# Quantisation helpers of a two-layer transformer step: joint small operations, halved convolution weights, earlier patch loads, and row scaling on ScalarE

### What is the reference?

```python
def act_quant(x):
    scale = 127.0 / jnp.clip(jnp.max(jnp.abs(x), axis=-1, keepdims=True), 1e-05)
    return jnp.clip(jnp.round(x * scale), -128, 127) / scale
...
h = bit_linear(x, w1)                       # act_quant(x), ternary w1
h = depthwise_conv1d(h.transpose(0, 2, 1), conv_w, conv_b)
h = h.transpose(0, 2, 1)
h = jax.nn.silu(h)
return bit_linear(h, w2)                    # act_quant(h), ternary w2
...
tokens = jnp.einsum('bnf,df->bnd', patches, w) + b
...
h = h + _L0_attn_ref(_layernorm(h, axis=-1), ...)
h = h + _L0_ffn_ref(_layernorm(h, axis=-1), ...)
h = h + _L1_attn_ref(_layernorm(h, axis=-1), ...)
h = h + _L1_ffn_ref(_layernorm(h, axis=-1), ...)
```

### Which lines change?

The step sizes, inverses, result scales and diagonals of the two quantisations, nine small VectorE operations in a step, become four that each do both, placed ahead of the convolution taps. The scaling of the normed rows (the multiply, and the add of the rounding constant) moves from VectorE to ScalarE, where it stands just ahead of the tanh. The convolution's weights and bias are halved once by a new VectorE operation, so the tanh needs no scale of its own and the constants of the second quantisation become those of the first. The reduction x_max moves ahead of one scaling of the hidden values. Patch pairs 2 and 3 are loaded as soon as pairs 0 and 1 have landed, ahead of several weights, and the later ones two at a time.

```diff
+        q_inv, q_out = qs[:, 0:4:2, :], qs[:, 1:4:2, :]
...
@@ -400,6 +401,9 @@
                 sp.dma_start(dst[:], a[name]).then_inc(attn0_w_in, 16)
             sp.dma_start(v_bias[:], a["bv0"].partition_broadcast(T)).then_inc(attn0_w_in, 16)
             sp.dma_start(v_bias1[:], a["bv1"]).then_inc(attn0_w_in, 16)
+            sp.wait_ge(patches_in, 32)
+            load_patches(2)
+            load_patches(3)
             sp.wait_ge(clears_done, 6)
             sp.dma_start(wo0[0:DH, :], a["wo0"]).then_inc(attn0_w_in, 16)
             sp.dma_start(wo0[DH:DH + 1, :], a["bo0"].unsqueeze(0)).then_inc(attn0_w_in, 16)
@@ -409,9 +413,11 @@
             sp.dma_start(rows[ROWS:ROWS + 1, :], a["zero_row"]).then_inc(zero_row_in, 16)
             for n in range(2, PAIRS):
 
-                sp.wait_ge(patches_in, 16 * n)
+                if n % 2 == 0 and n > 2:
+                    sp.wait_ge(patches_in, 16 * n)
+                    load_patches(n)
+                    load_patches(n + 1)
                 sp.wait_ge(text_in, 16 * n)
-                load_patches(n)
...
@@ -830,6 +836,8 @@
                 bank = HIDDEN_BANKS[g]
                 act.wait_ge(BK[bank], read_after(order, bank, f"hidden{g}", p))
                 wait(act, F["z_made"], p)
+                if p == 0:
+                    act.wait_ge(F["conv_halved"], 1)
                 for j in range(j0, j1):
                     act.activation(chunk(yc, j), chunk(hs, j), ACT.Identity, bias=conv[:, 3, j:j + 1],
                                    scale=conv[:, 1, j:j + 1]).then_inc(F["conv_mid"], 1)
...
+            def x_scale(p):
+
+                act.wait_ge(F["scaling_chain"], 3 * p + 2)
+                for b in range(2):
+                    ins = act.activation(x2[:, b, :], x2[:, b, :], ACT.Identity, bias=cf[0:T, CF.at("rounding")][:, 0:1],
+                                         scale=qs[:, 0, b:b + 1])
+                ins.then_inc(F["x_scaled"], 1)
+
             def tanh(p):
 
                 wait(act, F["z_int"], p)
                 if p < LAST:
                     act.wait_ge(F["conv_added"], 2 * (p + 1))
-                    act.activation(flat(z), flat(yc), ACT.Tanh, scale=0.5).then_inc(F["tanh_made"], 1)
+                    act.activation(flat(z), flat(yc), ACT.Tanh).then_inc(F["tanh_made"], 1)
                 else:
...
@@ -925,6 +940,8 @@
                     round_down(s - 6)
                 if live(s, 2, PAIRS):
                     move_pt_g(s - 2, 1)
+                if live(s, 4, PAIRS):
+                    x_scale(s - 4)
                 if live(s, 5, PAIRS):
                     tanh(s - 5)
                 if live(s, 2, PAIRS):
...
@@ -1195,6 +1212,7 @@
                     fw(dve.tensor_scalar(dst.rearrange("p c n -> p (c n)"), raw, -1.0, None, ALU.max))
 
             dve.wait_ge(attn1_w_in, 16 * 3)
+            dve.tensor_scalar(conv[:], conv[:], 0.5, None, ALU.mult).then_inc(F["conv_halved"], 1)
             dve.wait_ge(v_rows_projected, 1)
...
+                dve.wait_ge(F["conv_halved"], 1)
...
-                dve.wait_ge(F["scale2_made"], p + 1)
+                dve.wait_ge(F["diagonals_made"], p + 3)
...
@@ -1382,69 +1401,53 @@
             def x_max(p):
 
                 dve.wait_ge(S["x2_made"], 2 * p + 2)
-                dve.tensor_reduce(am[:, 0, :], x2[:], X, ALU.max, apply_absolute_value=True).then_inc(F["quant_chain"], 1)
...
-            def x_scale(p):
-
-                dve.wait_ge(F["quant_chain"], 4 * p + 3)
-                for b in range(2):
-                    ins = dve.tensor_scalar(x2[:, b, :], x2[:, b, :], qs[:, 0, b:b + 1], MAGIC, ALU.mult, ALU.add)
-                ins.then_inc(F["quant_chain"], 1)
+                dve.tensor_reduce(am[:, 0, :], x2[:], X, ALU.max, apply_absolute_value=True).then_inc(F["x_max_made"], 1)
 
             def x_round(p):
 
-                dve.wait_ge(F["quant_chain"], 4 * p + 4)
+                dve.wait_ge(F["x_scaled"], p + 1)
                 wait(dve, S["x2_turned"], p)
                 dve.tensor_scalar(xq[:], x2[:], -MAGIC, 127.0, ALU.add, ALU.min).then_inc(F["quantized"], 1)
 
...
+            def both(s):
+                return slice(0 if live(s, 4, PAIRS) else 1, 2 if live(s, 6, PAIRS) else 1)
+
+            def step_sizes(s):
+
+                k = both(s)
+                if live(s, 4, PAIRS):
+                    dve.wait_ge(F["x_max_made"], s - 3)
+                if live(s, 6, PAIRS):
+                    dve.wait_ge(BK["b"], read_after(order, "b", "turn_max", s - 6))
+                dve.tensor_scalar(am[:, k, :], am[:, k, :], 1e-5, 1.0 / 127.0, ALU.max, ALU.mult).then_inc(F["scaling_chain"], 1)
+
+            def inverse_steps(s):
+
+                k = both(s)
+                dve.wait_ge(F["scaling_chain"], 3 * (s - 4) + 1)
+                dve.reciprocal(q_inv[:, k, :], am[:, k, :]).then_inc(F["scaling_chain"], 1)
+
+            def result_scales(s):
+
+                k = both(s)
+                dve.tensor_tensor(q_out[:, k, :], am[:, k, :], f_mean[0:T, k].unsqueeze(2).broadcast_to([T, k.stop - k.start, 2]),
+                                  ALU.mult).then_inc(F["scaling_chain"], 1)
+
+            def diagonals(s):
+
+                k = both(s)
+                n = k.stop - k.start
+                dve.wait_ge(F["scaling_chain"], 3 * (s - 4) + 3)
+                wait(dve, F["spread1_made"], min(s - 4, PAIRS))
+                wait(dve, F["spread2_made"], max(s - 6, 0))
+                dve.tensor_tensor(diag[:, k].rearrange("t k b n -> t (k b) n"), ident[0:T, 0:T].unsqueeze(1).broadcast_to([T, 2 * n, T]),
+                                  qs[:, 1 + k.start:1 + k.stop, :].rearrange("t k b -> t (k b)").unsqueeze(2).broadcast_to([T, 2 * n, T]),
+                                  ALU.mult).then_inc(F["diagonals_made"], 1)
 
             def z_max(p):
 
                 dve.wait_ge(F["max_turned"], p + 1)
                 dve.tensor_reduce(am[:, 1, :], turned_max_of(p), X, ALU.max).then_inc(BK["b"], 1)
-
...
             def body1(s):
                 if live(s, 6, LAST - 1):
@@ -1458,20 +1461,18 @@
                     z_max(s - 6)
                 if live(s, 1, PAIRS):
                     variance1(s - 1)
-                if live(s, 6, PAIRS):
-                    z_step(s - 6)
+                if live(s, 4, PAIRS):
+                    x_max(s - 4)
                 if live(s, 5, PAIRS):
                     scale_hidden(s - 5, 2)
-                if live(s, 4, PAIRS):
-                    x_max(s - 4)
-                if live(s, 6, PAIRS):
-                    z_inverse(s - 6)
+                if s >= 4:
+                    step_sizes(s)
                 if live(s, 5, PAIRS):
                     scale_hidden(s - 5, 3)
-                if live(s, 4, PAIRS):
-                    x_step(s - 4)
-                if live(s, 6, PAIRS):
-                    z_diagonal(s - 6)
+                if s >= 4:
+                    inverse_steps(s)
+                    result_scales(s)
+                    diagonals(s)
                 if live(s, 5, PAIRS):
                     left_tap(s - 5)
                 if live(s, 5, LAST - 1):
@@ -1496,23 +1497,15 @@
                     round_parts(LAST)
                 if live(s, 2, PAIRS):
                     row_max(s - 2, 2)
-                if live(s, 4, PAIRS):
-                    x_inverse(s - 4)
                 if live(s, 2, PAIRS):
                     shift_scores(s - 2, 2)
                     row_max(s - 2, 3)
                 if live(s, 5, PAIRS):
                     add_left(s - 5)
-                if live(s, 4, PAIRS):
-                    x_unscale(s - 4)
                 if live(s, 5, PAIRS):
                     add_right(s - 5)
                 if live(s, 4, PAIRS):
-                    x_scale(s - 4)
-                    x_diagonal(s - 4)
                     x_round(s - 4)
-                if live(s, 6, PAIRS):
-                    z_unscale(s - 6)
                 if live(s, 3, PAIRS):
                     add_projected(s - 3)
...
@@ -1878,12 +1871,12 @@
                 ins.then_inc(F["hidden_made"], 1)
 
             def spread_scale1(p):
-                pe.wait_ge(F["diag1_made"], p + 1)
+                pe.wait_ge(F["diagonals_made"], p + 1)
                 bank_is_free("d", "spread1", p)
                 spread(spread_cols[0], diag[:, 0]).then_inc(F["spread1_made"], 1)
 
             def spread_scale2(p):
-                pe.wait_ge(F["diag2_made"], p + 1)
+                pe.wait_ge(F["diagonals_made"], p + 3)
                 bank_is_free("d", "spread2", p)
```

More of the change, by code:

```diff
@@ L354, in program @@
         o_bias_made = sem("o_bias_made")
-        FN = ("quant_chain quantized scale1_made diag1_made spread1_made hidden_made conv_mid left_made right_made conv_added tanh_made "
-              "z_made zmax_made max_turned diag2_chain diag2_made scale2_made spread2_made z_rounded z_int ffn_made out_stored "
```

(5 more changed lines are left out.)

### What did one profiled run look like?

The page is one execution under the profiler, slowest core; times in us unless marked ns, Lnnn a source line. Parts: engine busy times, 40 slices in busy tenths (PEclk is TensorE's granted clock), DMA queues, the critical chain, the costliest instruction groups (busy, mean ns, idle before and its releaser), DMA issues.

```text
span 820.8 us, 20814 instructions
## 1 busy us (share of the span) xinstructions
PE 754.1 (92%) x7213; PEld 696.5 (85%) x7213; DVE 583.4 (71%) x1452; ACT 460.8 (56%) x1064; POOL 383.6 (47%) x521
## 2 busy tenths in 40 slices
PE   4999999999999968799998999999999999999666
PEld 3999999999999957699998888888888888888555
DVE  1467777777777753144321358899999999999885
ACT  1455555555555532122221567788888888887572
POOL 1434555545556442222214677566666666653100
PEclk9999999999999977899999899999999999999788
DMA  6325321100000301677730000000000000000000
GB/s 179 102 66 205 69 60 16 27 8 9 9 9 16 98 10 38 200 208 212 218 92 21 8 15 11 8 16 15 15 16 16 15 15 16 15 10 8 8 15 14
DMA packets 27444, 43.27 MB, mean 53 GB/s; under 512 B 10553, under 2 KB 21726, under 8 KB 26830
## 3 DMA queue, kind: packets, MB, share of 16 engines
q1 hardware_dynamic: 17933, 33.03, 14.2%
q0 software_dynamic: 5808, 5.63, 3.1%
q10 hardware_dynamic: 3600, 3.28, 1.2%
HBM read 34.04 MB, written 7.88 MB: 51 GB/s over the span
## 4 chain that ended last, share of the span: by engine, by line
PE 59%; DVE 22%; issue 10%; DMA 5%; ACT 2%; POOL 1%; SPq 1%; DVEq 0%; ACTq 0%; POOLq 0%
PE bank_h L1642 6%; PE bank_d L1642 5%; PE bank_f L1618 4%; PE bank_e L1618 4%; PE bank_b L1605 4%; PE bank_a L1594 4%; PE bank_e L1799 3%; PE bank_g L1627 3%; PE bank_c L1653 3%; PE bank_c L1811 3%; PE bank_f L1799 3%; PE bank_d L1811 3%; PE bank_c L1594 3%; DVE diff L990 2%; DVE w L1309 2%
## 5 line engine op out<-in xcount | busy, mean ns | idle before, releaser
L510 POOL TENSOR_TENSOR qbd<-qt,consts_f 128x560 f32<-128x560 f32 x128 | 163.2, 1280 | 171.3 <-PE bank_e L1618 90.4
L657 ACT ACTIVATE prob<-diff 112x345 f32<-112x345 f32 x128 | 62.4, 488 | 33.1 <-DVE diff L990 32.9
L1642 PE MATMUL bank_h<-values,pt 69*69 69x68 f32 x1024 | 76.5, 230 | 3.0 <-ACT pt L674 2.7
L1642 PEld LDWEIGHTS bank_h<-values,pt 69*69 69x69 f32 x1024 | 71.9, 146 | 4.0 <-ACT pt L663 3.4
L1618 PEld LDWEIGHTS bank_e<-kt,qbd 128*112 128x112 f32 x640 | 72.2, 180 | 1.2
L1642 PEld LDWEIGHTS bank_d<-values,pt 69*69 69x69 f32 x1024 | 70.5, 143 | 2.2
L1618 PEld LDWEIGHTS bank_f<-kt,qbd 128*112 128x112 f32 x640 | 72.3, 180 | 0.0
L1618 PE MATMUL bank_e<-kt,qbd 128*112 128x69 f32 x640 | 71.9, 260 | 0.0
L1618 PE MATMUL bank_f<-kt,qbd 128*112 128x69 f32 x640 | 71.9, 260 | 0.0
L1642 PE MATMUL bank_d<-values,pt 69*69 69x68 f32 x1024 | 71.8, 226 | 0.0
L663 ACT ACTIVATE pt<-bank_g 69x336 f32<-69x336 f32 x128 | 57.3, 448 | 21.3 <-PE bank_g L1627 18.8
(11 more groups left out here) (220 smaller groups left out, 1884.0 us busy)
## 6 DMA issues: line engine op xcount, KB each, us to landing
w<-in_w SPq DMA_DIRECT2D x25, 512.0 KB, 3.9
w<-in_w SPq DMA_DIRECT2D x1, 4096.0 KB, 14.1
patches<-in_patches SPq DMA_DIRECT2D x16, 222.0 KB, 2.6
expert_results<-prob ACTq DMA_DIRECT2D x25, 128.0 KB
expert_rows<-x SPq DMA_DIRECT2D x16, 138.0 KB
out<-h SPq DMA_DIRECT2D x15, 138.0 KB
f_raw<-in_f SPq DMA_DIRECT2D x2, 1024.0 KB, 8.1
wqkv<-in_wqkv SPq DMA_DIRECT2D x2, 768.0 KB
```

Of the source, the lines that this page charges most:

```text
L510: pool.tensor_tensor(qbd[u % 2][:], q.broadcast_to([128, NG, HPB, QG]), head_mask.unsqueeze(1).unsqueeze(3).broadcast_to([128, NG, HPB, QG ...
L657: act.activation(prob[u % 2][:], diff[u % 2][:], ACT.Exp, scale=DH ** -0.5).then_inc(S["prob_made"], 1)
L1642: ins = mm(heads_out[b][:, hd * (DH + 1):(hd + 1 + AHEAD) * (DH + 1)], pt[u % 2][:, i, :, :].rearrange("k g q -> k (g q)")[:, 0:T], values ...
```

### What were the times without the change?

| | |
|---|---|
| median of 3 runs | 822.46 us (820.87 to 823.12) |
| the profiled execution, timed | 822.62 us |
| its span in the profile | 820.8 us |
| mean granted TensorE clock | 0.958 of full speed |
| busy: TensorE / VectorE / ScalarE / GpSimd | 754.1 / 583.4 / 460.8 / 383.6 us |
| chain that ended last: TensorE / VectorE / issue / DMA / ScalarE | 59% / 22% / 10% / 5% / 2% |

### What was expected?

VectorE was taken to bind the second pipeline before the change, ScalarE's full list ahead of the tanh to delay its gate after it. 822.5 + 9 (some 12 longer steps) - 3 (early patches) = 828.5 us; predicted 828, range 814 to 835.

### Did it help?

The edit cost 0.53% of the run time.

The changed kernel takes 826.1 us (median of 7 runs, 824.37 to 828.78) against 822.2 us before (7 runs, 818.77 to 823.3): a ratio of 1.0053, 95% interval 1.0034 to 1.0073. It is slower, by about 4 us. The profiled execution after took 824.37 us, the lowest of its seven, with a span of 822.6 us against 820.8 us.

The account below looks back on a forecast made before the run.

Parts of the forecast that it names:

- What binds: Second pipeline before the change: VectorE binds, busy 20.31 of a step's 20.50 us, against TensorE's 19.69 and ScalarE's 17.17.
- From the shift to the gate: Second pipeline, last score shift to gating product: scaling ahead of the tanh makes the gate come about 0.45 us later.
- From the gate to the next shift: Second pipeline, VectorE without a gap: doubled diagonal and result scales ahead of the shift add an estimated 0.3 us.
- The step and the sum: Second pipeline's step grows by about 0.75 us in some 12 steps, +9 us; the sum is 828.5 us.
- What VectorE was relieved of: Second pipeline: row scaling (0.61 us) and three of four pairs of small operations folded, 0.9 to 1.0 us a step.
- The early patches: Start, third embedding product: TensorE idles 4.73 us; earlier patches give back 3 us, as the next piece needs normed rows.
- The drain: Behind the some 12 steps of the second pipeline: should come out about even.
- The strongest way to the other side: ScalarE takes the scaling in its gaps, 12 steps shorten by 0.8 us each, ending near 810 us; faster 0.27.

### Why was the prediction right, and where its terms were off?

The main cause of the measured slowdown (826.1 us against 822.2 us) is the place of the row scaling in ScalarE's in-order list. Ahead of the tanh that list had no gap: from the end of the last subtraction of a row maximum from the attention scores that ScalarE waits for (the shift, on VectorE) it worked on without idling until the tanh ended, with only 0.5 us to spare before VectorE's gating product (the gate), which needs the tanh. About 1 us more there made VectorE stand idle for 1.06 us in each step, ahead of the rounding that needs the scaled rows, and the step of the second pipeline grew from 20.50 to 21.05 us. With this move alone, all else as before, the step was 20.99 us and the kernel took 826.8 us against 821.1 us. With the same scaling on the same engine one piece earlier in the list, where ScalarE had waited 1.1 to 1.3 us for VectorE, the step was 20.23 us and the kernel took 814.1 us. With the scaling back on VectorE and all else as changed, the step was 20.49 us and the kernel took 817.5 us.

- **What binds.** The prediction held VectorE for the limit of the second pipeline before the change, and the loop through ScalarE's list for the limit after it. It held: after the change VectorE was less busy (19.62 us of a step against 20.31) and the step was longer all the same.
- **From the shift to the gate.** Predicted: 0.45 us longer. Measured: 0.35 us (7.00 to 7.35 us). The two activations of the scaling took 1.08 us, and the first started 0.98 us ahead of the tanh, as put; the tanh came 0.83 us later after the shift than before, since the pieces ahead of it followed one another a little closer. The wait that was named is only half right: VectorE was put to wait for the tanh, ahead of the gate, and it waited for the scaled rows, ahead of the rounding. In the changed kernel both come out alike, as the tanh ended 0.03 us ahead of the gate; with the move alone it ended 0.09 us ahead, so there the rounding's wait set the gate. No run holds one of the two waits and not the other; both follow from the same place in the list.
- **From the gate to the next shift.** Predicted: 0.3 us longer, for the doubled diagonal (measured 0.44 us against 0.29) and the result scales ahead of the shift. Measured: 0.19 us (13.50 to 13.69).
- **The step and the sum.** The two give 0.54 us where 0.75 was predicted, and twelve steps cost 6.7 us where 9 was predicted. This term was over-sized by a third, and that is nearly all of the distance between the predicted sum of 828.5 us and the measured 826.1 us.
- **What VectorE was relieved of.** Predicted: 0.9 to 1.0 us a step, from the scaling and from three of four pairs of small operations folded. This step failed, though the sum did not use it. All four pairs were folded, eight operations (not nine) into four, and still the relief was only 0.5 to 0.6 us. Without its wait of 1.06 us VectorE would have come to the gate 6.29 us after the shift (7.35 - 1.06), 0.71 us sooner than before, less the 0.19 us more ahead of the shift: about 0.5 us. In the kernel with the scaling one piece earlier the step was 0.27 us shorter than before with 0.32 us of waiting in it: about 0.6 us. Nearly all of it is the scaling's. With the scaling kept on VectorE, the joint operations left the step at 20.49 us against 20.50: they saved 0.22 us between the shift and the gate and cost 0.18 us between the gate and the shift. Two of the operations folded away (a reciprocal between a row maximum and its shift, a result scale between two additions) had stood in the time in which VectorE waits for its own last result, and had cost nothing. The Trainium skill, "VectorE: DVE Perf Modes", Rules for kernel authors, advises to minimise the count of operations in a chain. This trace bears that out only in part: without these two operations the starts of their neighbours stayed 0.61 and 1.39 us apart.
- **The early patches.** Predicted: 3 us back, since the normed rows would bound the next piece. Measured: 2.95 us at the first gate in the trace of the changed kernel, with TensorE then waiting 1.02 us for those rows, and 3.2 us in the median of the kernel with the early patches alone (817.95 us, ratio 0.9962, interval 0.9935 to 0.9989). In the traces of the four kernels with the early patches the first gate started at 506.17 to 509.19 us, in the two without at 511.31 and 511.90, so a single trace gives the 3 us only roughly. A part that was not foreseen: the third embedding product took 1.78 us at a granted clock of 1.00, after 1.71 us of idling, where it had taken 3.33 us at 0.50, after 4.73 us.
- **The drain.** Predicted: even. In the profiled executions the steps behind the twelve gave back 2.0 us: they lost 0.9 us up to the gate of step 19, where the scaling stood ahead of the tanh again, and gained 2.9 us behind it, where the last block of 22 idle products (fillers whose results nothing reads) took 2.62 us at a granted clock of 1.00 and not 4.90 us at 0.50. Why the slow stretch of the clock fell elsewhere was not tried apart. The work that was moved may have its part in it: the three kernels with the scaling on ScalarE all took 2.62 us there, the three with it on VectorE 3.89 to 4.90, in one trace each. Nor need the 2.0 us be those of a usual run, as the profiled execution after lies 1.7 us below its median: 822.2 us with the twelve steps (+6.7) and the patches (-2.95) is already 825.9 us, an estimate from these terms, where the median is 826.1.
- **The strongest way to the other side.** That ScalarE would take the scaling in its gaps did not happen at the place where the change put it. It is what happens one piece earlier, where the kernel took 814.1 us; the step fell by 0.27 us to 20.23 us and not by the 0.8 us that was put for it, because VectorE was relieved of 0.6 us only and the gate still waited 0.32 us for the tanh.

The Trainium skill, "Perfetto Trace Analysis", Optimizing Scalar/DVE Operations, says that offloading some work to ScalarE may make sense where VectorE is saturated. The runs here agree for one place in the list and not for the other: 0.26 us a step gained against the scaling on VectorE (20.49 to 20.23), or 0.56 us lost (20.49 to 21.05), for the same two activations.

### What carries over to other kernels?

Work moved to a less busy engine is priced at the place in that engine's in-order list where it lands: look there for a wait that it can fill, and follow the list from the last thing that it waited for to the next thing that someone waits for. A share of busy time (here ScalarE's 17.17 of 20.50 us) does not tell whether there is room at that place. Before small operations are folded together, look at the distance between their neighbours: here two operations that filled the wait for a dependent result had cost nothing (0.61 and 1.39 us from neighbour to neighbour with and without them).

### What did the runs show that was not expected?

Start to start, VectorE's dependent pairs (row maximum and shift, first and second addition) keep 0.61 and 1.39 us whether or not a small independent operation stands between them, against 0.42 and 1.20 us from the same operations to an independent one behind them (568.57 to 568.99, 570.03 to 571.23): 0.19 us of each pair was free for other work.

TensorE's clock in the drain moved the end by some 2 us from one kernel's trace to the next: the last block of 22 idle products took 4.90 us in the kernel before and with the early patches alone, 3.89 us with the scaling back on VectorE, and 2.62 us in the other three profiles, all with the scaling on ScalarE. In the kernel before, TensorE had stood idle for 2.20 us and then, after 0.44 us of work, for 1.63 us ahead of that block; in the changed kernel for 0.16 and 1.46 us.
